# Half products of strip pairs in another order, w3's signs in two tiles of their own, a wider ring in Wo

**Profiler page.** The page is one execution under the profiler, slowest core; times in us unless marked ns, Lnnn a source line. Parts: engine busy times, 40 slices in busy tenths (PEclk is TensorE's granted clock), DMA queues, the critical chain, the costliest instruction groups (busy, mean ns, idle before and its releaser), DMA issues.

```text
span 2545.3 us, 34088 instructions; the slowest of 8 cores (2518.2 to 2545.3 us)
## 1 busy us (share of the span) xinstructions
PE 2396.9 (94%) x11414; PEld 1091.4 (43%) x11414; DVE 1436.3 (56%) x1982; ACT 1183.1 (46%) x1451; POOL 99.4 (4%) x159
## 2 busy tenths in 40 slices
PE   4999999988899999999998999998999999999998
PEld 2444444444344444444443444443444444444443
DVE  5578978666667676776666667766652111111111
ACT  4667877754465546455455555555540111011011
POOL 1000000000000000000000000000000000000000
PEclk9999999999899999999999999999999999999999
DMA  7897888687764556666556555556548221122220
GB/s 254 257 301 229 235 235 241 203 263 234 268 231 154 201 203 226 209 211 216 181 167 214 180 187 203 184 193 211 177 148 279 112 112 74 55 112 109 98 67 34
DMA packets 91386, 475.26 MB, mean 187 GB/s; under 512 B 9936, under 2 KB 10064, under 8 KB 57552
## 3 DMA queue, kind: packets, MB, share of 16 engines
q1 hardware_dynamic: 71968, 371.36, 44.0%
q0 software_dynamic: 19248, 101.72, 11.8%
HBM read 404.88 MB, written 68.16 MB: 186 GB/s over the span
## 4 chain that ended last, share of the span: by engine, by line
PE 58%; DVE 14%; DMA 12%; issue 8%; ACT 6%; DVEq 0%; SPq 0%; ACTq 0%; POOLq 0%; POOL 0%
PE psb L840 12%; PE psa L840 11%; PE psb L833 9%; PE psa L613 9%; PE psa L833 9%; DMA arena<-w2s 5%; DMA w3f<-arena 3%; DVE arena L1325 3%; ACT arena L1016 2%; PE psa L596 2%; DVE arena L1425 2%; DVE arena L1152 1%; DVE arena L1320 1%; DVE arena L1384 1%; DMA arena<-w3s 1%
## 5 line engine op out<-in xcount | busy, mean ns | idle before, releaser
L833 PE MATMUL psa<-arena 128*128 128x512 bf16 x2408 | 548.7, 383 | 45.2 <-DVE arena L1391 44.4
L833 PE MATMUL psb<-arena 128*128 128x512 bf16 x2408 | 550.8, 382 | 3.5 <-DVE arena L1391 3.5
L1152 DVE BATCH_NORM_STATS2 arena<-arena 128x6 f32<-128x512 f32 x256 | 163.7, 681 | 512.8 <-ACT arena L1109 478.2
L833 PEld LDWEIGHTS psa<-arena 128*128 128x128 bf16 x2408 | 234.7, 98 | 339.4 <-issue 65.0
L1016 ACT ACTIVATE arena<-arena 128x2048 bf16<-128x2048 f32 x132 | 263.7, 1998 | 250.1 <-DVE arena L1325 212.9
L833 PEld LDWEIGHTS psb<-arena 128*128 128x128 bf16 x2408 | 236.4, 99 | 299.7 <-issue 25.8
L840 PE MATMUL psa<-arena 128*128 128x512 fp8e4 x1408 | 307.4, 380 | 3.7 <-DMA arena<-w3f 3.6
L613 PE MATMUL psa<-arena 128*128 128x512 bf16 x1280 | 308.9, 379 | 0.6 <-DVE arena L1197 0.6
L840 PE MATMUL psb<-arena 128*128 128x512 fp8e4 x1408 | 305.2, 379 | 0.0
L1320 DVE TENSOR_TENSOR arena<-arena 128x2048 bf16<-128x2048 bf16 x86 | 105.4, 1225 | 199.2 <-ACT arena L1016 199.2
L840 PEld LDWEIGHTS psa<-arena 128*128 128x128 bf16 x1408 | 138.0, 98 | 171.8 <-issue 7.3
(11 more groups left out here) (134 smaller groups left out, 2272.9 us busy)
## 6 DMA issues: line engine op xcount, KB each, us to landing
arena<-w3s SPq DMA_DIRECT2D x88, 1024.0 KB, 6.5
arena<-w1s SPq DMA_DIRECT2D x88, 512.0 KB, 8.1
arena<-w2s SPq DMA_DIRECT2D x88, 512.0 KB, 7.4
arena<-w1s SPq DMA_DIRECT2D x44, 1024.0 KB, 6.0
arena<-w2s SPq DMA_DIRECT2D x44, 1024.0 KB, 6.1
arena<-x POOLq DMA_DIRECT2D x32, 1024.0 KB, 9.0
hids<-arena POOLq DMA_DIRECT2D x44, 512.0 KB, 4.6
arena<-wqk SPq DMA_DIRECT2D x40, 512.0 KB, 5.2
```

The costliest lines, as they stand in the source:

```text
L833: mm = pe.matmul(bank(4 * j + BANKS[prod]), w[:, 128 * d:128 * d + 128], tokens(prod, j, d), start=(d == 0 and prod in (1, 4, 5, 6)), stop ...
L1152: return dve.bn_stats(st_[:, 6 * b:6 * b + 6], src[:, 512 * b:512 * b + 512]).then_inc(s, 1)
```

**Starting point.**

| what | value |
|---|---|
| time, median of 3 (lowest to highest) | 2532.85 us (2530.87 to 2691.69) |
| the profiled execution: its own time, span of its slowest core | 2546.83 us, 2545.3 us |
| granted TensorE clock, mean of the slowest core | 0.985 |
| TensorE (PE) busy | 2396.9 us, 94% of the span |
| VectorE (DVE) busy | 1436.3 us, 56% |
| ScalarE (ACT) busy | 1183.1 us, 46% |
| DMA mean | 187 GB/s |

**Reference program.**

```python
x = x + layernorm(attn(layernorm(x)))      # linear attention: 16 heads, 4 kv heads, q/k: rope, elu + 1
x = x + layernorm(ffn(layernorm(x)))

def attn(x):                               # S = 2048, D = 2048, head 128, causal by a running state
    q, k, v = x @ Wq.T, x @ Wk.T, x @ Wv.T
    ...                                    # state += k v^T; z += k; out = (q state) / (q z + eps)
    return out @ Wo.T

def quantize(w):                           # to -1, 0, +1; gamma is a mean over the whole matrix
    gamma = mean(abs(w))
    return clip(round(w / (gamma + 1e-8)), -1, 1)

def ffn(x):                                # w1, w2: 5632 x 2048, w3: 2048 x 5632
    hidden = sigmoid(x @ quantize(w1).T) * (x @ quantize(w2).T)
    return hidden @ quantize(w3).T
```

**Patch.**

- `ORDER`: the 14 half products of a pair stand in another order; block 0's last output product (3,0) is the tenth of them instead of the eleventh, and (7,0), (2,0), (4,0) stand among those of block 1. `OUTS` and the queues of VectorE and ScalarE follow.
- w3's signs go straight into two fp8 tiles of their own (`w3t[k % 2]`) with their own semaphores; before, they passed through the tile `sb` and the counter `c_q` that the signs of w1 and w2 use. The weight sums s1 and s2 have one buffer each instead of two.
- In Wo, the ring has eight buffers (four more where cos and sin lay) up to block 8; blocks 0 to 8 have five pieces (3 A, 2 D) and later ones three, instead of four. VectorE takes its pieces after the second norm, ScalarE one eviction earlier.
- At the start, the loads of x tiles 1 to 3 wait for 5, 7, 8 casts of wv instead of 2, 4, 6.

```diff
         for i in range(NT):
-            gamma(("b", i), "ADAD")
+            gamma(("b", i), "ADADA" if i < 9 else "ADA")
...
+            if lo <= n <= hi:
+                sl = (n - lo + 4) % 8
+            elif lo2 <= n <= hi2:
+                sl = (8, 9, 10, 11, 0, 1, 2, 3)[(n - lo2) % 8]
+            else:
+                sl = n % 4
...
-ORDER = [(1, 0), (6, 0), (5, 0), (1, 1), (6, 1), (5, 1), (7, 0), (2, 0), (4, 0), (7, 1), (3, 0),
-         (2, 1), (4, 1), (3, 1)]
-OUTS = [(1, 2), (0, 0), (1, 0), (1, 3), (0, 2), (0, 1), (1, 1), (0, 3)]
+ORDER = [(1, 0), (6, 0), (5, 0), (1, 1), (2, 0), (7, 0), (6, 1), (4, 0), (5, 1), (3, 0), (7, 1), (2, 1),
+         (4, 1), (3, 1)]
+OUTS = [(1, 2), (0, 0), (1, 0), (0, 2), (0, 1), (1, 3), (1, 1), (0, 3)]
...
+        ring += [f32(CS + 4096 * n, 1024) for n in range(4)]
...
-        wsum = [[b16(w + 2048 * k, 1024) for k in range(3)] for w in (WS0, WS1)]
+        s1_t, s2_t = b16(WS0, 1024), b16(WS0 + 2048, 1024)
+        s4_t = [b16(w + 4096, 1024) for w in (WS0, WS1)]
...
-        w3t = f8(W3T, 2048)
+        w3t = [f8(W3T, 2048), f8(WS1, 2048)]
...
                 if p is None:
-                    if sl >= 4:
+                    if sl >= 8:
+                        sp.wait_ge(t_o, 64)
+                        sp.wait_ge(t_st, 60)
+                        sp.wait_ge(t_nd, 64)
+                        sp.wait_ge(a_fin, NU)
+                    elif sl >= 4:
                         sp.wait_ge(a_xn, NT)
...
                 if 1 <= i < 4:
-                    pool.wait_ge(r_act, (2, 4, 6)[i - 1])
+                    pool.wait_ge(r_act, (5, 7, 8)[i - 1])
...
             def store_w3(k):
-                pool.wait_ge(c_q, SC.signs[("w", k)])
-                pool.dma_start(out=w3f[k], in_=w3t).then_inc(w_st, 16)
+                pool.wait_ge(w_q, k + 1)
+                pool.dma_start(out=w3f[k], in_=w3t[k % 2]).then_inc(w_st[k % 2], 16)
...
-            def signs(row):
...
+            def signs(k, part=None):
+                n = SC.n[("q", k)]
+                m = k // 2
+                w = m % 2
+                if part != 1:
+                    act.wait_ge(s_ld[SC.slot[n]], 16 * SC.use[n])
...
+                    act.activation(qop[m % 2][k % 2], cring[SC.slot[n]], AF.Sign, bias=thr[:, 2 * w:2 * w + 1])
+                if part != 0:
+                    after(act, c_q, k)
+                    act.activation(sb, cring[SC.slot[n]], AF.Sign, bias=thr[:, 2 * w + 1:2 * w + 2]).then_inc(c_sgn, 1)
+
+            def sign3(k):
+                n = SC.n[("w", k)]
+                act.wait_ge(s_ld[SC.slot[n]], 16 * SC.use[n])
+                if k == 0:
+                    act.wait_ge(g_thr, 3)
+                after(act, w_st[k % 2], 16 * (k // 2))
+                act.activation(w3t[k % 2], cring[SC.slot[n]], AF.Sign, bias=thr[:, 4:5],
+                               saturate=False).then_inc(w_sgn, 1)
...
                 if i < NT:
+                    use_pieces(("b", i))
                     copy_o(i, 2)
-                    use_pieces(("b", i))
                     copy_o(i, 3)
...
                 if m + 1 < NPAIR:
-                    signs(("q", 2 * m + 3))
+                    signs(2 * m + 3, 0)
                 if w3:
-                    signs(("w", w3[0]))
+                    sign3(w3[0])
+                if m + 1 < NPAIR:
+                    signs(2 * m + 3, 1)
                 sigmoid(m, 1, 2)
                 sigmoid(m, 0, 0)
                 sigmoid(m, 1, 0)
                 if w3:
-                    signs(("w", w3[1]))
+                    sign3(w3[1])
...
-                if i < NT:
-                    use_pieces(("b", i), 0, 1)
-                else:
+                if i == NT:
                     threshold(1, 4, 2)
                 x1_tile(i - 1)
...
-                    use_pieces(("b", i), 1)
+                    use_pieces(("b", i))
                     stat_o(i, 2)
...
             for m in range(1, NPAIR + 1):
+                more = m + 1 < NPAIR
                 if m >= 2:
                     out12(m - 1, 1)
                     hidden(m - 1, 0, 3)
                 if m == NPAIR:
                     break
                 sum_u2(m, 0)
-                for k in Q3_AT.get(m - 1, [])[1:]:
-                    ternary(("w", k))
-                if m + 1 < NPAIR:
-                    add_signs(("q", 2 * m + 2))
-                sum_u2(m, 1)
-                if m + 1 < NPAIR:
-                    add_signs(("q", 2 * m + 3))
-                    s12(m + 1)
+                for k in Q3_AT.get(m - 1, [])[:1]:
+                    ternary(k)
+                if more:
+                    add_signs(2 * m + 2)
                 sum_u3(m, 0)
                 out22(m, 0)
-                if m + 1 < NPAIR:
-                    s34(m + 1)
                 hidden(m, 1, 2)
                 hidden(m, 0, 0)
+                for k in Q3_AT.get(m - 1, [])[1:]:
+                    ternary(k)
                 out21(m, 0)
+                hidden(m, 1, 0)
                 abs_sum(m, 0, 1)
-                hidden(m, 1, 0)
+                sum_u2(m, 1)
+                if more:
+                    add_signs(2 * m + 3)
+                out12(m, 0)
+                hidden(m, 0, 2)
+                if more:
+                    s12(m + 1)
+                    s34(m + 1)
+                hidden(m, 0, 1)
                 sum_u3(m, 1)
                 out22(m, 1)
-                for k in Q3_AT.get(m, [])[:1]:
-                    ternary(("w", k))
                 hidden(m, 1, 3)
-                out12(m, 0)
-                hidden(m, 0, 2)
-                hidden(m, 0, 1)
                 out21(m, 1)
                 hidden(m, 1, 1)
                 abs_sum(m, 1, 3)
```

More of the change, by code:

```diff
@@ L117, in __init__ @@
         hi = max(n for r in range(44) for n in self.at.get(("u", r), []))
-        self.last_wide = hi
-        seen, last = [0] * 8, [None] * 8
+        lo2 = min(n for i in range(9) for n in self.at[("b", i)])
+        hi2 = max(n for i in range(9) for n in self.at[("b", i)])
+        self.last_wide, self.last_wide2 = hi, hi2
+        seen, last = [0] * 12, [None] * 12
         self.slot, self.use, self.prev = [], [], []
         for n in range(len(self.rows)):
-            sl = (n - lo + 4) % 8 if lo <= n <= hi else n % 4
+            if lo <= n <= hi:
[4 more added lines that the diff above has]
+                sl = n % 4
             seen[sl] += 1
@@ L225, in __init__ @@
         for row in self.rows:
-            if row[0] in "qw":
+            if row[0] == "q":
                 c += 1
@@ L355, in build_nc @@
         cs_ld = sem("cossin_ld")
-        r_ld = [sem(f"ring_ld{n}") for n in range(8)]
+        r_ld = [sem(f"ring_ld{n}") for n in range(12)]
         r_act, r_dve = sem("ring_act"), sem("ring_dve")
@@ L381, in build_nc @@
         w_s1, w_s2, c_w = sem("w_s1"), sem("w_s2"), sem("c_w")
-        w_st = sem("w3_st")
+        w_sgn, w_q = sem("w_sgn"), sem("w_q")
+        w_st = [sem(f"w3_st{n}") for n in range(2)]
         w_ld = [sem(f"w3_ld{n}") for n in range(6)]
@@ L459, in load_strip @@
                     else:
-                        sp.wait_ge(b_u, 8)
-                        sp.wait_ge(b_cp, 8)
+                        sp.wait_ge(r_act, PC.cnt[PC.last_wide2]["A"])
+                        sp.wait_ge(r_dve, PC.cnt[PC.last_wide2]["D"])
                 elif SC.rows[p][0] == "g":
@@ L465, in load_strip @@
                 elif SC.rows[p][0] == "w":
-                    sp.wait_ge(c_q, SC.signs[SC.rows[p]])
+                    sp.wait_ge(w_q, SC.rows[p][1] + 1)
                 else:
@@ L491, in _ @@
             sp.wait_ge(h_st[1], 16 * 20)
-            sp.wait_ge(c_sgn, 2 * NHC + NHC)
+            sp.wait_ge(c_sgn, 2 * NHC)
+            sp.wait_ge(w_q, NHC)
             sp.wait_ge(c_g3[0], 44 - 18)
@@ L498, in load_w3 @@
                 sp.dma_start(out=w3q[:, lo:hi], in_=w3f[lo:hi].rearrange("h p o -> p h o")).then_inc(w_ld[n], 16)
-            sp.wait_ge(w_st, 16 * NHC)
+            sp.wait_ge(w_st[0], 16 * NHC // 2)
+            sp.wait_ge(w_st[1], 16 * NHC // 2)
             sp.wait_ge(c_u, done_u(NPAIR - 1, 5, 1))
@@ L556, in _ @@
                     store_hid(m - 1, 0)
-                for k in Q3_AT.get(m - 1, [])[1:]:
-                    store_w3(k)
-                for k in Q3_AT.get(m, [])[:1]:
+                for k in Q3_AT.get(m - 1, []):
                     store_w3(k)
@@ L787, in weights @@
                 qa, qb = qop[m % 2]
-                s1, s2, s4 = wsum[m % 2]
-                return {1: qa[:, 0:1024], 2: qa[:, 1024:2048], 3: s4, 4: qb[:, 1024:2048], 5: s1, 6: s2,
+                return {1: qa[:, 0:1024], 2: qa[:, 1024:2048], 3: s4_t[m % 2], 4: qb[:, 1024:2048], 5: s1_t, 6: s2_t,
                         7: qb[:, 0:1024]}[prod]
@@ L1006, in signs @@
                         act.wait_ge(c_u, end_u(m - 2))
-                    dst = qop[m % 2][k % 2]
-                else:
[L1009 to L1016, removed]
```

(40 more changed lines are left out.)

**After the run.** Slower: a run takes 8.1% more time than it did.

The changed kernel takes 2736.9 us (median of 4 runs, 2733.75 to 2740.3), before 2532.39 us in the same comparison; the ratio is 1.081 with a 95% interval of 1.0789 to 1.0831. It is slower by about 204 us; the forecast was 2523 us, at most 2560. Medians of the kernel before and of some experiments include executions that the chip ran in a slower state, so comparisons with the kernel before go by the ratios, which leave those out.

A forecast was written before the change was run, and what follows sets the result against it. TensorE was taken as busy 94% of the span, so only its idle time could be won; 20 - 12 - 15 - 3 = -10 us gave 2523 us, range 2485 to 2560.

The forecast's parts named there:

- 1 to 1.5 us of stall per odd pair: Strip pairs without w3: nine VectorE steps, 6.3 to 7.2 us, against three products, 5.2 us; 20 us lost over 19 pairs.
- with w3 the 45 us fall to some 30 to 35: Strip products in pairs with w3: TensorE's 45.2 us idle, nearly all for out22, shrinks, winning 10 to 15 us.
- The way to the slow side: w3's sign on ScalarE awaits an earlier strip's store: 22 pairs stall 1.5 us more, about 2570 us; over 2% slower 0.08.
- Wo and the start: Wo: 15 of 27.5 us behind the second layernorm won; start: x1 to x3 behind wv's pieces, about 3 us won.

**Why the prediction was wrong.**

The main cause of the 204 us is a loop over the ring of strips that the change closed in the pairs that turn w3 into signs. The ternary of w3's second strip, which frees a buffer of that ring, was put some 9 us later in VectorE's queue, and the sign of w3's next first strip was put ahead of a half sign of w2's or w1's strip in ScalarE's queue. So each pair had to wait for ternary, a 6.4 us load, w3's sign, the half sign, add_signs, the weight sums and out22 (the addition that frees the bank of the pair's last product, (3,1)), one after the other, before that product, and the next ternary stood behind products after that one: 35.9 us a turn against 24.2 us of products. With only the two ScalarE calls swapped the kernel took 2542.16 us (ratio to before 1.0006, 0.9975 to 1.0037) instead of 2736.9; with only the ternaries and their stores put back where they stood, 2552.34 us (1.0045, 1.002 to 1.0069).

Point by point:

- The forecast said that the strip products lose time nearly only through out22, and that the new order would add 1 to 1.5 us of stall per odd pair and less per even one where no w3 is signed, 20 us in all, since VectorE has nine steps ahead of out22 of block 1 (the second block of 512 tokens) and TensorE only three products. That was right: 1.36 us in an odd pair and 0.46 us in an even one, with another 0.35 us there for sum_u2 that was not forecast; 18.0 us over pairs 1 to 20.
- The step that failed: "with w3 the 45 us fall to some 30 to 35". The waits for out22 in these pairs grew to 188.6 us, and the whole stretch by 199.7 us. The forecast added up VectorE's operations within one pair, as though its inputs were there. It did not ask who frees the buffer into which the next w3 strip is loaded. Before, the second ternary stood directly behind sum_u2 of block 0; after, the first one stands there, in one pair at 1521.38 us, and the second ended at 1532.89 us, and the load could only start then. That w3's long operations no longer hurt block 0 did come true: with the ScalarE calls swapped and the ternaries put back, both together, the waits for out22 in these pairs are 15.8 us, less than the 30 to 35 of the forecast.
- The way to the slow side was half seen: that w3's sign would hold back the half sign that add_signs needs. It named the wrong thing that the sign waits for: the store of an earlier strip, where it was the load of its own. With three tiles for w3's signs instead of two, so that the store is out of the way, the ratio to before stayed at 1.0788 (1.0719 to 1.0857); with the ternaries, and so the loads, early again, it was 1.0045 (1.002 to 1.0069). And it was sized at 1.5 us a pair, where 161 us more waiting over 23 pairs are 7.
- The clock was left out. After waits of 7.3 to 10.9 us the granted clock had fallen (0.86 between 1500 and 1600 us), and eight matmuls took, after one of them, 3.49 us instead of 1.89; pairs 21 to 43 lost some 39 us more than before in this way, beside the waiting.
- Wo and the start were forecast to win 18 us and won 8.9 on core 4. In Wo, for which 15 were forecast, all waits for the second norm but the first are gone, but that one grew to 15.8 us, so that their sum fell only from 22.0 to 15.8 us. The forecast did not price when the new buffers come free: the first load into them waited 18.7 us for the end of the attention, and ScalarE's first piece came 10 us later than before. This is read from the trace; no run put the old buffers back for that block. At the start, for which 3 us were forecast, TensorE's waits for the first norm and for ScalarE's eviction fell from 36.4 to 34.5 us.

With the swap and the early ternaries together the kernel took 2505.79 us, ratio 0.9866 (0.982 to 0.9912). The order of the products and the tiles, which are in that kernel, were not what made it slow; the stalls in the pairs without w3, 18 us, remain in it.

The Trainium skill, "Perfetto Trace Analysis", section Optimization Strategy, says that the same gap repeating on an engine that should be saturated can mean that there is too little memory for the next tile, naming the buffer count. The trace agrees in part: the gap of 7.3 to 10.9 us came in each of 21 pairs from a ring buffer not yet free, but a different order in the queues, with the same three buffers, was enough to remove it.

**What to carry to other kernels.**

When an operation that frees a buffer is moved later in its queue, follow the buffer, not the operation: free, load, first user, and everything that stands behind that first user in its in-order queue, back to the operation that frees the next buffer. If this comes round, its length is the least time of an iteration, however idle each engine is; here it was 35.9 us against 24.2. An operation that waits for a load belongs behind those in the same queue that feed the critical engine and don't need that load.

**What the runs showed of the hardware.**

Short waits and long ones cost TensorE differently. With the ScalarE calls swapped, waits of 0.8 to 1.9 us in each pair left the granted clock at 1.00 between 1500 and 1600 us (TensorE 91.80 us busy in 100). In the changed kernel, with waits of 7.3 to 10.9 us, it was 0.86 in the same stretch, and the first eight matmuls after each of them took 3.2 to 3.6 us instead of 1.89, that is the lower of the two levels, 1.2 instead of 2.4 GHz, for most or all of them. But the length of a single wait does not tell it alone. With the ternaries alone put back, a wait of 3.14 us was followed by eight matmuls in 1.89 us, and one of 2.08 us by eight in 3.29:

```profile
1356.79 1.89 PE L850 MATMUL psb<-arena 128*128 128x512 bf16 x8 [3.14 <-DVE arena L1407]
...
1819.00 3.29 PE L850 MATMUL psb<-arena 128*128 128x512 bf16 x8 [2.08 <-DVE arena L1407]
```

The Trainium skill, "TensorE: Matmul & The Clock Gate", Part 1, says that the throttled state is the default and activity releases it; the rows after the long waits agree.
